# A fused attention and expert layer on 8 cores: both tiles of x load behind the last kv chunk, and idle transposes stand in TensorE's first waits

## The chip, the cores and the metric

One Trainium2 chip, eight cores, one program on each. Each core computes one of the eight sequences, with no exchange between them. The metric is the device time in microseconds of the slowest core. A profile is one execution of the same program; it records every core, and its page is that of the slowest.

## The reference

```python
# per core: x [256, 1024], ctx_4096 [256, 1024]
def layer(x, ctx):
    ln = layernorm(x)                                 # no scale, no shift
    hidden = concat([ctx, ln], axis=0)                # 512 keys
    q = (ln @ Wq.T)                                   # 16 heads of 96
    k = hidden @ Wk.T; v = hidden @ Wv.T              # 4 kv heads of 96
    out = softmax(q k^T / sqrt(96)) v                 # 4 query heads share a kv head
    x = x + tanh(g_xattn) * (out @ Wo.T)
    h = layernorm(x)
    shared = relu(h @ up_w)**2 @ down_w
    moe = (h @ fc1_w @ expert_w) * sum(top2(h @ gate_w)) @ fc2_w
    return x + tanh(g_ffn) * layernorm(shared + moe, ln_gamma, ln_beta)
```

All is float32. The kernel gives each product to TensorE as three products of parts: every operand is split into a rounded part (hi) and the remainder (lo), and hi·hi, hi·lo and lo·hi are summed.

## The kernel before

The work is one long list of steps (`steps_main`), which TensorE runs in order; ScalarE (ACT) rounds the hi parts and reads banks, VectorE (DVE) and GpSimd (POOL) subtract to get the lo parts, and SyncE (SP) issues nearly all transfers on one queue in the order in which they are written. The engines wait for each other by semaphores only.

The change touches the opening of the program:

- **The context's keys and values.** The combined weight of keys and values comes in eight chunks (`kvA` 0 to 7, 128 rows each, called units 0 to 7 in the loads, tiles `w_st` and `kv_st`). The context comes in five parts, `c_st`; part 4 serves chunks 6 and 7. For each chunk TensorE multiplies key columns (L1211) and value columns (L1220) in three parts, hi·hi, hi·lo, lo·hi. The third part needs the unit's lo, `kvw_lo`, which GpSimd makes for units 2 to 7 (L740), key columns first and then value columns.
- **x.** It comes as two tiles of 128 rows, `rows`, by `load_x(0)` and `load_x(1)`. For each tile VectorE takes the statistics (L894, L824, L826), ScalarE a guess of the inverse deviation by Ln and Exp (`guess_rstd`, L583, L585), VectorE one Newton step and the shift (L832, L834, L838), and ScalarE writes the normalised rows `xn` (`normalise`, L595). TensorE transposes them, four 128x128 blocks to a bank (`ln1T`, L1115); ScalarE copies each bank as hi and VectorE subtracts for lo, into `x_parts` (`x_split`).
- **What follows.** The step `("vB", 0)`, values of the first tile of x, is the first to read `x_parts` (its first matmul is the first L1087 of the program). It begins only when VectorE has released the first half's bank. The second tile of x is transposed inside it, behind its fourth and sixth row blocks (`RIDERS`).
- **The clock.** `keep_busy` runs transposes of the identity into bank 7, whose results nobody reads; `WARM` = 15 of them stand at the very start.

In the order before, SP issues unit 4, x tile 0, unit 5, context part 4, units 6 and 7, x tile 1. `ln1T` of the first tile stands between chunks 6 and 7. ScalarE takes the first tile's guess between units 4 and 5, and VectorE takes its statistics ahead of context part 4.

Of the kernel before, what the change touches and what calls it, by code (L numbers as in the profile page):

```python
# [37 lines left out]
KC = DIM // P  # L38
# [28 lines left out]
PRING = 6  # L67
LO_EARLY = 3
WARM = 15
TRING = 4  # L70

LO_DVE = [U_KV, U_KV + 1, UNITS - 1]
# [9 lines left out]
def steps_main():  # L82
    s = []
    for kc in range(KC):
        s += [("kvA", kc)]
        s += [("ln1T", 0, half) for half in range(2)] if kc == KC - 2 else []
    s += [("vB", 0)] + [("kB", t) for t in range(HT)] + [("vB", 1)]
    s += [("q", 0, t) for t in range(HT)] + [("q", 1, 0), ("q", 1, 1)]
    for i in range(SLOTS + 1):
# [201 lines left out]
def layer_kernel(nc, x, ctxT, g_x, g_f, w_kv, w_q, w_o, w_fc1, w_exp, w_up, w_down, w_gate, gamma, beta, out):  # L291
    ctx = ExitStack()
    with ctx:
# [203 lines left out]
        def _(sp):  # L497
# [23 lines left out]
            load_unit(3)  # L521
            load_ctx(3)
            load_unit(4)
            load_x(0)
            load_unit(5)
            load_ctx(4)
            load_unit(6)
            load_unit(7)
            load_x(1)
            sp.dma_start(gate_st[:, :, :], w_gate).then_inc(gate_loaded, 16)  # L530
            for u in range(U_Q, UNITS):
# [15 lines left out]
        def _(act):  # L547
# [79 lines left out]
            split_w(3)  # L627
            split_c(3)
            split_w(4)
            guess_rstd(0)  # L630
            split_w(5)
            split_w(6)
            normalise(0, False)
            split_w(7)
            for half in range(2):
                x_split(("ln1T", 0, half), x1_hi)
            normalise(1)
# [148 lines left out]
        def _(dve):  # L786
# [101 lines left out]
            split_w(1)  # L888
            split_c(2)
            split_c(3)  # L890
            for tt in range(TT):
                dve.wait_ge(x_loaded[tt], 16)
                for h in range(2):
                    op = v_.bn_stats(bn[:, tt, h, :], rows[:, tt, h * HALF:(h + 1) * HALF])  # L894
                statistics(tt, op)
                if tt == TT - 1:
                    for half in range(2):
                        x_split(("ln1T", 0, half), x1_hi)
                inverse(tt)
                if tt == 0:  # L900
                    split_c(4)
            for half in range(2):
                x_split(("ln1T", 1, half), x1_hi)
            for t in range(HT):
# [177 lines left out]
        def _(pe):  # L1082
# [88 lines left out]
            for s in STEPS:  # L1171
                kind, u = s[0], unit_of(s)
                if kind == "kvA":
# [6 lines left out]
                    if first:  # L1180

                        for part, (wp, cp) in enumerate(parts):
                            if part == 0:
                                pe.wait_ge(keys_hi, 1)
                                pe.wait_ge(c_hi_done, 1)
                            else:
                                pe.wait_ge(c_ready if part == 1 else keys_lo, 1)
                            for t in range(HT):
                                mm(bank[BANK["kA", t][0]][:, 0:SEQ], wp[:, t * P:(t + 1) * P], cp[:, 0, :],
                                   start=part == 0, stop=False)  # L1190
                        pe.wait_ge(w_hi_done, 1)
                    for part, (wp, cp) in enumerate(parts):
                        start, stop = first and part == 0, final and part == 2
                        if part == 0:
                            if C_PART[kc] == len(C_PARTS) - 1:
                                pe.wait_ge(last_c_hi, 1)
                            else:
                                pe.wait_ge(c_hi_done, C_PART[kc] + 1)
                            if U_KV + kc in KEYS_FIRST:
                                pe.wait_ge(key_cols_hi, kc)  # L1200
                            else:
                                pe.wait_ge(w_hi_done, kc + 1)
                        elif part == 1:
                            pe.wait_ge(c_ready, C_PART[kc] + 1)
                        elif U_KV + kc in LO_DVE:
                            unit_split(pe, U_KV + kc)
                        else:
                            pe.wait_ge(key_cols_lo, kc - 1)
# [205 lines left out]
```

## Time and profile before

| | |
|---|---|
| median of 3 runs | 301.71 us (301.19 to 331.78) |
| the profiled execution's own time | 300.36 us |
| its span, slowest core (core 2) | 298.5 us |
| spans of all cores | 296.3 to 298.5 us |
| TensorE busy, core 2 | 286.2 us (96%) |
| VectorE, ScalarE, GpSimd busy | 157.5 (53%), 169.7 (57%), 207.0 us (69%) |
| granted clock, mean | 0.992 to 0.996 |

The span runs from the first to the last instruction of a core; the execution's own time is 1.9 us above the longest span. One of the three timed runs is far above the others; the sums below stand against the profiled execution. The busy time of TensorE counts matmuls as records show them, with modelled ends, so that 96% says that it seldom waits and not that it is at its peak. In a timeline row, the bracket holds the idle time of that engine just ahead of the row and who ended it.

### The profile page before, as it was taken

What the parts mean: (1) busy time and instruction counts of PE and PEld (TensorE: products, weight loads), DVE (VectorE), ACT (ScalarE), POOL (GpSimd) and SP (SyncE); (2) the same over time, 40 slices, a digit from 0 to 9 for tenths busy, and PEclk for the clock granted to TensorE, in tenths of its full rate; (3) what the DMA queues carried; (4) which work ended last, traced back from release to release, by engine and by line L of the source; (5) the groups of instructions that cost most, each with busy time, mean ns of one, the idle gap of its engine ahead of it and who ended that gap; (6) DMA issues with size and microseconds to landing.
All of it is one profiled execution on the core that took longest, in us unless ns stands there. A gap on an engine that the chain in (4) does not pass through costs nothing.

```text
span 298.5 us, 4249 instructions; the slowest of 8 cores (296.3 to 298.5 us)
## 1 busy us (share of the span) xinstructions
PE 286.2 (96%) x1571; PEld 245.9 (82%) x1571; DVE 157.5 (53%) x282; ACT 169.7 (57%) x283; POOL 207.0 (69%) x113
## 2 busy tenths in 40 slices
PE   6889999999999999999999999999999999999990
PEld 6779999988988988778888878898888888888780
DVE  4365434874675976976454623597676500000375
ACT  3555695477768788988651561636655653344200
POOL 0366085769788799983979332488899899998600
PEclk9999999999999999999999999999999999999998
DMA  6995025540141042352446084144555666776003
GB/s 158 305 322 205 3 84 156 183 143 33 39 142 51 21 143 70 103 180 72 141 141 210 20 265 141 66 151 146 204 172 186 208 201 220 217 217 200 3 23 120
DMA packets 13509, 42.26 MB, mean 142 GB/s; under 512 B 1840, under 2 KB 3120, under 8 KB 13488
## 3 DMA queue, kind: packets, MB, share of 16 engines
q1 hardware_dynamic: 13200, 41.98, 43.7%
q8 instruction: 13, 0.21, 0.3%
q14 instruction: 8, 0.07, 0.1%
q10 hardware_dynamic: 288, 0.00, 0.0%
HBM read 40.93 MB, written 1.05 MB: 141 GB/s over the span
## 4 chain that ended last, share of the span: by engine, by line
PE 83%; POOL 5%; DMA 4%; DVE 3%; ACT 2%; SPq 2%; issue 1%; DVEq 0%
PE bank L1087 16%; PE bank L1089 16%; PE bank L1088 16%; PE bank L1093 10%; PE bank L1094 5%; DMA rows<-in_x 4%; PE bank L1126 2%; PE bank L1312 2%; PE bank L1326 2%; PE bank L1314 2%; PE bank L1313 2%; PE bank L1327 2%; PE bank L1328 2%; POOL p_lo L740 2%; POOL w_lo L740 2%; PE bank L1115 1%
## 5 line engine op out<-in xcount | busy, mean ns | idle before, releaser
L740 POOL TENSOR_TENSOR w_lo<-w_st,w_hi 128x1024 fp32r<-128x1024 f32 x57 | 138.0, 2438 | 46.2 <-ACT w_hi L548 46.2
L548 ACT ACTIVATE w_hi<-w_st 128x1024 fp32r<-128x1024 f32 x57 | 59.5, 1052 | 22.9 <-PE bank L1089 19.4
L1093 PE MATMUL bank<-x_parts,w_hi 128*128 128x512 f32 x128 | 45.8, 402 | 0.0
L1094 PE MATMUL bank<-x_parts,w_lo 128*128 128x256 f32 x128 | 35.9, 281 | 0.0
L740 POOL TENSOR_TENSOR p_lo<-t,p_hi 128x512 fp32r<-128x512 f32 x24 | 30.7, 1290 | 4.3 <-ACT p_hi L681 4.2
L1093 PEld LDWEIGHTS bank<-x_parts,w_hi 128*128 128x128 f32 x128 | 24.1, 188 | 6.1 <-POOL w_lo L740 0.3
L1087 PE MATMUL bank<-x_parts,w_hi 128*128 128x256 f32 x96 | 27.3, 285 | 0.0
L1088 PE MATMUL bank<-x_parts,w_hi 128*128 128x256 f32 x96 | 27.1, 282 | 0.0
L1089 PE MATMUL bank<-x_parts,w_lo 128*128 128x256 f32 x96 | 27.1, 282 | 0.0
L931 DVE TENSOR_REDUCE row_max<-bank 128x1 f32<-128x512 f32 x32 | 21.6, 690 | 8.6 <-PE bank L1126 8.1
L1094 PEld LDWEIGHTS bank<-x_parts,w_lo 128*128 128x128 f32 x128 | 24.2, 189 | 0.0
L797 DVE TENSOR_TENSOR extra_lo<-w_st,extra_hi 128x1024 fp32r<-128x1024 f32 x1 | 2.6, 2575 | 40.1 <-ACT extra_hi L548 40.1
L1087 PE MATMUL bank<-w_hi,h_hi 128*128 128x512 f32 x60 | 23.3, 389 | 0.0
L1088 PE MATMUL bank<-w_lo,h_hi 128*128 128x512 f32 x60 | 23.3, 389 | 0.0
L1089 PE MATMUL bank<-w_hi,h_lo 128*128 128x512 f32 x60 | 23.3, 389 | 0.0
L1088 PEld LDWEIGHTS bank<-x_parts,w_hi 128*128 128x128 f32 x96 | 18.3, 191 | 0.6
L724 ACT ACTIVATE bank<-t 128x256 f32<-128x256 f32 x16 | 6.2, 389 | 21.8 <-DVE t L1044 21.8
L1087 PEld LDWEIGHTS bank<-x_parts,w_hi 128*128 128x128 f32 x96 | 18.3, 191 | 0.2
L1089 PEld LDWEIGHTS bank<-x_parts,w_lo 128*128 128x128 f32 x96 | 18.3, 191 | 0.0
L678 ACT ACTIVATE t<-bank 128x512 f32<-128x512 f32 x24 | 14.4, 598 | 6.5 <-PE bank L1314 6.3
L1044 DVE TENSOR_REDUCE t<-bank 128x256 f32<-128x512 f32 x16 | 11.0, 690 | 12.6 <-PE bank L1094 12.5
L548 ACT ACTIVATE q_hi<-bank 96x256 fp32r<-96x256 f32 (+1 forms) x24 | 9.1, 380 | 13.9 <-PE bank L1089 13.8
(196 smaller groups left out, 716.0 us busy)
## 6 DMA issues: line engine op xcount, KB each, us to landing
w_st<-in_w_down SPq DMA_DIRECT2D x20, 512.0 KB, 4.1
w_st<-in_w_up SPq DMA_DIRECT2D x16, 512.0 KB, 3.4
w_st<-in_w_q SPq DMA_DIRECT2D x12, 512.0 KB, 3.4
w_st<-in_w_o SPq DMA_DIRECT2D x12, 512.0 KB, 3.3
w_st<-in_w_fc SPq DMA_DIRECT2D x4, 512.0 KB, 3.3
kv_st<-in_w_kv SPq DMA_DIRECT2D x4, 384.0 KB, 12.3
w_st<-in_w_kv SPq DMA_DIRECT2D x3, 384.0 KB, 7.8
rows<-in_x SPq DMA_DIRECT2D x2, 512.0 KB, 12.4
```

What stands on the lines that cost most here:

```text
L548: copy = lambda o, i_: nc.scalar.activation(o, i_, ACT.Copy)
L678: nc.scalar.activation(t32[:, k % TRING, :], bank[b][:, :], ACT.Exp, scale=SCALE)
L724: nc.scalar.activation(bank[b][:, 0:SEQ], t32[:, n % TRING, 0:SEQ], ACT.Relu).then_inc(relu_done, 1)
L740: return nc.gpsimd.tensor_tensor(out_, x32, hi.bitcast(F32), ALU.subtract)
L931: v_.reduce_max(row_max[:, tt * GROUP + h:tt * GROUP + h + 1], bank[b][:, :], AX.X).then_inc(read[b], 1)
L1044: v_.reduce_sum(tile, bank[b][:, :].rearrange("p (a s) -> p s a", a=2), AX.X).then_inc(sum_done, 1)
L1087: mm(out_, w, m, start=first, stop=False)
L1088: mm(out_, w, ml, start=False, stop=False)
L1089: return mm(out_, wl, m, start=False, stop=final)
L1093: mm(bank_.rearrange("p (a s) -> p a s", a=2), w, parts, start=first, stop=False)
L1094: return mm(bank_[:, 0:SEQ], wl, parts[:, 0, :], start=False, stop=final)
L1126: mm(bank[b][:, :], q_hi[g % 2][0:HD, h, tt * P:(tt + 1) * P], k_hi[0:HD, g, :, :].rearrange("p c s -> p (c s)"), start=True, stop=True).t ...
```

## The change

SP issues both tiles of x behind unit 7. ScalarE takes the first tile's statistics guess and its normalisation behind unit 7, and VectorE takes them behind context part 4. TensorE transposes the first tile behind chunk 7, where before it did so ahead of it. Fourteen transposes of the identity are added in three places: 5 ahead of the value columns of chunk 0, 4 ahead of their third part, 5 ahead of chunk 1. No arithmetic on data is changed.

```diff
--- before.py
+++ after.py
@@ -67,6 +67,7 @@
 PRING = 6
 LO_EARLY = 3
 WARM = 15
+FILL = {"value_hi": 5, "value_lo": 4, "chunk_1": 5}
 TRING = 4
 
 LO_DVE = [U_KV, U_KV + 1, UNITS - 1]
@@ -83,7 +84,7 @@
     s = []
     for kc in range(KC):
         s += [("kvA", kc)]
-        s += [("ln1T", 0, half) for half in range(2)] if kc == KC - 2 else []
+        s += [("ln1T", 0, half) for half in range(2)] if kc == KC - 1 else []
     s += [("vB", 0)] + [("kB", t) for t in range(HT)] + [("vB", 1)]
     s += [("q", 0, t) for t in range(HT)] + [("q", 1, 0), ("q", 1, 1)]
     for i in range(SLOTS + 1):
@@ -521,11 +522,11 @@
             load_unit(3)
             load_ctx(3)
             load_unit(4)
-            load_x(0)
             load_unit(5)
             load_ctx(4)
             load_unit(6)
             load_unit(7)
+            load_x(0)
             load_x(1)
             sp.dma_start(gate_st[:, :, :], w_gate).then_inc(gate_loaded, 16)
             for u in range(U_Q, UNITS):
@@ -627,11 +628,10 @@
             split_w(3)
             split_c(3)
             split_w(4)
-            guess_rstd(0)
             split_w(5)
             split_w(6)
-            normalise(0, False)
             split_w(7)
+            normalise(0)
             for half in range(2):
                 x_split(("ln1T", 0, half), x1_hi)
             normalise(1)
@@ -888,6 +888,7 @@
             split_w(1)
             split_c(2)
             split_c(3)
+            split_c(4)
             for tt in range(TT):
                 dve.wait_ge(x_loaded[tt], 16)
                 for h in range(2):
@@ -897,8 +898,6 @@
                     for half in range(2):
                         x_split(("ln1T", 0, half), x1_hi)
                 inverse(tt)
-                if tt == 0:
-                    split_c(4)
             for half in range(2):
                 x_split(("ln1T", 1, half), x1_hi)
             for t in range(HT):
@@ -1188,9 +1187,14 @@
                             for t in range(HT):
                                 mm(bank[BANK["kA", t][0]][:, 0:SEQ], wp[:, t * P:(t + 1) * P], cp[:, 0, :],
                                    start=part == 0, stop=False)
+                        keep_busy(NBANK - 1, FILL["value_hi"])
                         pe.wait_ge(w_hi_done, 1)
                     for part, (wp, cp) in enumerate(parts):
                         start, stop = first and part == 0, final and part == 2
+                        if first and part == 2:
+                            keep_busy(NBANK - 1, FILL["value_lo"])
+                        elif kc == 1 and part == 0:
+                            keep_busy(NBANK - 1, FILL["chunk_1"])
                         if part == 0:
                             if C_PART[kc] == len(C_PARTS) - 1:
                                 pe.wait_ge(last_c_hi, 1)
```

SyncE, from the fifth load on, before. `kv_st` are units 4 to 7, `c_st` the context, `rows` the tiles of x:

```order
L507 DMA c_st<-in_ctxT 128x2x256
L503 DMA kv_st<-in_w_kv 128x768
L510 DMA rows<-in_x 128x1024
L503 DMA kv_st<-in_w_kv 128x768
L507 DMA c_st<-in_ctxT 128x2x256
L503 DMA kv_st<-in_w_kv 128x768 x2
L510 DMA rows<-in_x 128x1024
L530 DMA gate_st<-in_w_gate 128x64
```

and after:

```order
L508 DMA c_st<-in_ctxT 128x2x256
L504 DMA kv_st<-in_w_kv 128x768 x2
L508 DMA c_st<-in_ctxT 128x2x256
L504 DMA kv_st<-in_w_kv 128x768 x2
L511 DMA rows<-in_x 128x1024 x2
L531 DMA gate_st<-in_w_gate 128x64
```

The first tile of x moves back past units 5 to 7 and context part 4; the second keeps its place.

ScalarE, from the split of context part 3 on, before. `kvw_hi` are units 4 to 7, `rstd` the guess, `xn` the normalised rows, `x_parts` the hi copy of the transposes:

```order
L548 ACTIVATE c_hi<-c_st 128x512
L548 ACTIVATE kvw_hi<-kv_st 128x384 x2
L583 ACTIVATE rstd_106<-mv,eps 128x1
L585 ACTIVATE rstd_106<-rstd_106 128x1
L548 ACTIVATE kvw_hi<-kv_st 128x384 x2
L548 ACTIVATE kvw_hi<-kv_st 128x768
L595 ACTIVATE xn<-rows,shift,rstd 128x512 x2
L548 ACTIVATE kvw_hi<-kv_st 128x768
L548 ACTIVATE x_parts<-bank 128x4x128 x2
```

and after:

```order
L549 ACTIVATE c_hi<-c_st 128x512
L549 ACTIVATE kvw_hi<-kv_st 128x384 x4
L549 ACTIVATE kvw_hi<-kv_st 128x768 x2
L584 ACTIVATE rstd_106<-mv,eps 128x1
L586 ACTIVATE rstd_106<-rstd_106 128x1
L596 ACTIVATE xn<-rows,shift,rstd 128x512 x2
L549 ACTIVATE x_parts<-bank 128x4x128 x2
```

The splits of units 5, 6 and 7 no longer stand behind anything of x, and no unit's split stands between the guess and the copy of the transposes.

TensorE around the first tile's transposes (`bank<-ident,xn`), before. The rows ahead are chunk 6's third part, those behind it chunk 7:

```order
L1211 MATMUL bank<-c_hi,kvw_lo 128x256 x3
L1220 MATMUL bank<-kvw_lo,c_hi 128x384 x2
L1115 MATMUL bank<-ident,xn 128x128 x8
L1211 MATMUL bank<-c_hi,kvw_hi 128x256 x3
L1220 MATMUL bank<-kvw_hi,c_hi 128x384 x2
L1211 MATMUL bank<-c_lo,kvw_hi 128x256 x3
L1220 MATMUL bank<-kvw_hi,c_lo 128x384 x2
L1211 MATMUL bank<-c_hi,kvw_lo 128x256 x3
L1220 MATMUL bank<-kvw_lo,c_hi 128x384 x2
L1087 MATMUL bank<-kvw_hi,x_parts 128x384
```

and after:

```order
L1215 MATMUL bank<-c_lo,kvw_hi 128x256 x3
L1224 MATMUL bank<-kvw_hi,c_lo 128x384 x2
L1215 MATMUL bank<-c_hi,kvw_lo 128x256 x3
L1224 MATMUL bank<-kvw_lo,c_hi 128x384 x2
L1114 MATMUL bank<-ident,xn 128x128 x8
L1086 MATMUL bank<-kvw_hi,x_parts 128x384
```

Nothing stands any more between the transposes and the first matmul that reads their split.

## Rows read from the trace of the kernel before

**Rows 1.** Page, the TensorE clock over the span in 40 slices:

```profile
PEclk9999999999999999999999999999999999999998
```

**Rows 2.** Cores view: span and mean granted clock of three cores:

```profile
core 0: 296.7 us, clock 0.993
...
core 2: 298.5 us, clock 0.996
...
core 7: 297.3 us, clock 0.996
```

**Rows 3.** Timeline, the first matmul on x of cores 0, 2 and 7:

```profile
26.35 0.34 PE L1087 MATMUL bank<-kvw_hi,x_parts 128*128 128x384 f32 x1
...
28.45 0.34 PE L1087 MATMUL bank<-kvw_hi,x_parts 128*128 128x384 f32 x1
...
27.12 0.34 PE L1087 MATMUL bank<-kvw_hi,x_parts 128*128 128x384 f32 x1
```

**Rows 4.** Timeline of core 2: start, length, engine, operation, [idle before, releaser]:

```profile
16.13 2.15 POOL L740 TENSOR_TENSOR kvw_lo<-kv_st,kvw_hi 128x384 fp32r<-128x384 f32 x2 [0.24 <-ACT kvw_hi L548]
...
17.79 1.29 DVE L894 BATCH_NORM_STATS2 bn<-rows 128x6 f32<-128x512 f32 x2 [1.36 <-DMA rows<-in_x]
...
18.34 0.62 PE L1220 MATMUL bank<-kvw_lo,c_hi 128*128 128x384 f32 x2
...
19.36 0.29 ACT L583 ACTIVATE rstd<-mv,eps 128x1 f32<-128x1 f32 x1 [2.88 <-DVE mv L824]
...
19.79 0.92 ACT L548 ACTIVATE kvw_hi<-kv_st 128x384 fp32r<-128x384 f32 x2
...
20.38 6.51 POOL L740 TENSOR_TENSOR kvw_lo<-kv_st,kvw_hi 128x384 fp32r<-128x384 f32 x6 [2.09 <-ACT kvw_hi L548]
...
20.44 0.59 PE L1211 MATMUL bank<-c_hi,kvw_hi 128*128 128x256 f32 x3 [1.48 <-ACT kvw_hi L548]
```

**Rows 5.** Timeline of core 2, unit 4 landed to x tile 1 landed:

```profile
15.53 0.94 ACT L548 ACTIVATE kvw_hi<-kv_st 128x384 fp32r<-128x384 f32 x2 [0.30 <-DMA kv_st<-in_w_kv]
...
20.55 0.22 DVE L838 TENSOR_SCALAR shift<-mv,rstd 128x1 f32<-128x1 f32 x1
...
21.79 1.51 ACT L595 ACTIVATE xn<-rows,shift,rstd 128x512 f32<-128x512 f32 x2
...
23.25 1.29 DVE L894 BATCH_NORM_STATS2 bn<-rows 128x6 f32<-128x512 f32 x2 [0.16 <-DMA rows<-in_x]
```

**Rows 6.** Windows view of core 2: busy by engine, clock, DMA share, GB/s:

```profile
15.50:23.30 7.80, 6.16 (x42) 5.62 (x41) 5.63 (x11) 4.53 (x10) 5.47 (x6) 1.00 0.97 324
```

**Rows 7.** Timeline of core 0, from its last chunks to the split of x:

```profile
18.26 6.52 POOL L740 TENSOR_TENSOR kvw_lo<-kv_st,kvw_hi 128x384 fp32r<-128x384 f32 x6 [0.60 <-ACT kvw_hi L548]
...
22.90 0.62 PE L1220 MATMUL bank<-kvw_lo,c_hi 128*128 128x384 f32 x2
...
23.36 1.03 PE L1115 MATMUL bank<-ident,xn 128*128 128x128 f32 x8
...
24.15 0.60 PE L1211 MATMUL bank<-c_hi,kvw_hi 128*128 128x256 f32 x3
...
24.73 1.29 DVE L797 TENSOR_TENSOR x_parts<-bank,x_parts 128x512 fp32r<-128x512 f32 x2 [1.45 <-ACT x_parts L548]
```

**Rows 8.** Timeline of core 7, GpSimd:

```profile
19.04 6.52 POOL L740 TENSOR_TENSOR kvw_lo<-kv_st,kvw_hi 128x384 fp32r<-128x384 f32 x6 [0.37 <-ACT kvw_hi L548]
```

**Rows 9.** Timeline of core 2, TensorE: its opening transposes and two early waits:

```profile
1.53 3.46 PE L1106 MATMUL bank<-ident 128*128 128x128 f32 x15 [1.53 <-POOL ident L752]
...
7.30 0.59 PE L1220 MATMUL bank<-kvw_hi,c_hi 128*128 128x384 f32 x2 [0.76 <-ACT kvw_hi L548]
...
12.02 0.60 PE L1211 MATMUL bank<-c_hi,kvw_hi 128*128 128x256 f32 x3 [0.36 <-ACT kvw_hi L548]
```

**Rows 10.** Timeline and windows of core 2, last matmul and clock:

```profile
290.95 0.39 PE L1089 MATMUL bank<-extra_hi,h_lo 128*128 128x512 f32 x1
...
296.00:298.40 2.40, 0.00 (x0) 0.00 (x0) 0.00 (x0) 0.00 (x0) 0.00 (x0) 0.50 0.59 219
```

## The prediction

> **What bounds the kernel now.** I read the spans of the cores first, then the opening of the slowest core in the order of time, then the same stretch on two others, because the metric is a maximum over cores. The page's clock row shows one full level from the second slice to the last but one [rows 1], and TensorE is busy almost throughout, so a time can only come out of the places where TensorE stands. The cores end at 296.7, 298.5 and 297.3 us [rows 2]; they start their first matmul on x at 26.35, 28.45 and 27.12 us [rows 3]. The differences are 270.35, 270.05 and 270.18 us. So all that lies behind that matmul takes the same 270.2 us on every core, and a core's span is decided in its first 28 us. The change touches nothing behind that point except by time, so the question is only when the first matmul on x starts.
>
> In core 2's opening the reader is to see one chain [rows 4]. x tile 0 lands at 17.79; VectorE's statistics follow; ScalarE stood 2.88 us waiting for them, and only behind its Ln at 19.36 does it split unit 5 at 19.79, though nothing in that row waits for a transfer. TensorE had ended chunk 4 at 18.96 and stands 1.48 us until that split. GpSimd stands as well, from 18.28 (16.13 + 2.15) to 20.38. That stall is real on core 2, but on core 0 GpSimd lost only 0.60 us there and on core 7 only 0.37 us [rows 7, 8].
>
> **The change part by part.**
>
> *The stall ahead of chunk 5* goes: unit 5 is queued ahead of x, so its landing is earlier by x tile 0's transfer, and ScalarE's guess is behind all splits. What is late next is GpSimd. It takes 6.51 us for the lo parts of units 5 to 7, 2.17 us each [rows 4]. On core 2 it can start at 18.28 instead of 20.38 and is done with unit 7 at 18.28 + 6.51 = 24.8. From the end of a unit's lo to the end of its chunk on TensorE I take core 0's: GpSimd ends the second of its three units at 18.26 + 2/3 of 6.52 = 22.61, and the transposes behind that chunk start at 23.36 [rows 7], 0.75 us later. So chunk 7 ends at 25.55 on core 2. On core 0 it is 18.26 - 0.60 + 6.52 + 0.75 = 24.95, on core 7 19.04 - 0.37 + 6.52 + 0.75 = 25.95.
>
> *The split of x's first tile is uncovered.* Before, chunk 7 stood between the transposes and their first reader. On core 0 the transposes start at 23.36, chunk 7 at 24.15, and VectorE's two lo parts at 24.73, the first of them done after half of 1.29 us, at 25.4 [rows 7]. A wake-up of TensorE on top is 0.15 us (GpSimd's unit 4 ended at 18.28, its second reader could not start before 18.34, so 0.05 to 0.2). So the reader may start 2.2 us behind the start of the transposes. The transposes themselves are 0.8 us of that, and were paid before too. Newly exposed are 1.4 us on every core. Nothing covers them: the next step on TensorE is the reader itself. The bounds are 1.2 (no wake-up and the second group of transposes ahead of the first half's need) and 1.9 us (the halves come apart, see next).
>
> *x tile 0 comes later.* Its transfer moves behind units 5 to 7 and context part 4, into the slot just ahead of x tile 1. Core 2 had unit 4 at 15.53 and x tile 1 at 23.25 [rows 5]; 2.49 MB of this kernel's own queue lie between, at 324 GB/s of traffic [rows 6]. x tile 1's own 0.52 MB are 1.6 us at that rate, so tile 0 now lands at 21.7. Bounds: 21.3 and, if the two tiles land together, 23.25. Behind it: statistics to the start of the shift 20.55 - 17.79 = 2.76 us, shift 0.22, both normalisations 1.51 [rows 4, 5], which makes 26.2. Then ScalarE, which can copy the first half only when both normalisations are written, 0.6 us, and VectorE's 0.65 with two wake-ups of 0.15: 27.75. So on core 2 the two paths end together: 25.55 + 2.2 = 27.75 by GpSimd and TensorE, 27.75 by x. With the second half of the transposes in ScalarE's way once, I take 27.9.
>
> The Trainium skill, "DMA: Bandwidth & Descriptors", section on queues, rings and completion order, says that each DMA engine consumes the descriptors of one issuing queue in ring order while completions need not keep it. By ring order alone tile 0 lands one transfer ahead of tile 1, as I take it; by the freedom of completion it may land with tile 1. The landings of rows 5 are in the order of issue, so the trace agrees with the first.
>
> *The fourteen idle transposes.* The fifteen at the start took 3.46 us, 0.23 each at the low level [rows 9]; eight at the full level took 0.79, 0.10 each [rows 7]. Fourteen are 1.4 to 3.2 us. They lie in TensorE's waits: 0.76 us ahead of 7.30 and 0.36 ahead of 12.02 on core 2 [rows 9]. What does not fit delays TensorE in chunks 0 to 2 by up to 1 us. From chunk 4 on GpSimd sets the pace (its units take 2.17 us) and its start is set by the landing of unit 2, so the delay is absorbed. On the path: 0, with 0.3 us as the upper bound on a core where TensorE has no slack before chunk 7. A gain is bounded by the low level's share of the opening: were it to rise a microsecond earlier, 0.5 us of work is gained in front of a wait that ends by transfer, hence 0.
>
> *VectorE's context part 4 ahead of the statistics, and SP:* context part 4 lands well ahead of chunk 6's start, as before; nobody is queued behind VectorE's wait for it that could run earlier. SP's two issues change places and no semaphore of the later loads hangs on x. The second tile of x keeps its slot. Its guess stands behind the first tile's copies, as before, and its normalised first half is written some 2.15 us behind the first matmul on x, where its transposes stand 2.6 us behind. Cost 0, but the slack is only 0.4 us where it was 1.5.
>
> **The sum.** First matmul on x, after against before: core 0, 24.95 + 2.2 = 27.15 against 26.35, 0.8 later. Core 2, 27.9 against 28.45, 0.55 earlier. Core 7, 25.95 + 2.2 = 28.15 against 27.12, 1.0 later. The mean core loses, the slowest core loses its stall, and the slowest is now core 7: 28.15 + 270.2 = 298.35 against 298.5. So -0.15 us on the profiled execution, 300.36 to 300.2. The median shown, 301.71, is 1.35 us above that execution, with the same composition, so the forecast is 301.6 us: no change that a measurement can tell from none, for which I take 2% (6 us).
>
> **The rivals.**
>
> *A, the stall was the whole story, and the tail is short.* If executions often have a core like core 2, and x lands early enough, the slowest core gains 1.48 us and up to 0.4 more of GpSimd's gap, and pays little because the halves of the split overlap. For it: the metric is a maximum, and core 2 was the maximum. Against: the 1.4 us of the tail are in the rows of every core. It gives 301.7 - 1.5 = 300.2 us.
>
> *B, the tail and the late landing add up: slower.* Place: the slowest core's wait ahead of the first matmul on x. If both tiles land together, tile 0 lands at 23.25 on such a core and the reader starts 6.05 us behind, at 29.3, 0.85 us later than before; on a core that had no stall it is 1.4 us of tail and 0.6 of landing, 2.0 us. It decides when x tile 0 lands later than 27.75 - 6.05 = 21.7. For it: the pieces are all in series now, and transfers were the slowest thing of this stretch (DMA share 0.97 [rows 6]). Against: landings kept their order. It gives 302.6 to 303.7 us, say 303.1.
>
> *C, the clock.* TensorE now stands some 0.3 to 0.8 us ahead of the transposes and 1.2 behind them. If the granted clock fell in that gap, the transposes and the start of x's part would run at 1.2 GHz; a stretch of 3.5 us at that level (as the opening transposes [rows 9]) costs 1.75 us on top of the forecast, 303.4 us. For it: behind the last matmul at 290.95 the clock is seen at half level [rows 10]. Against: that is seen only from 296.0 on, some 5 us later, and the stall of 1.48 us on core 2 left the level as it was [rows 1]. The Trainium skill, "TensorE: Matmul & The Clock Gate", section on oscillation, tells of kernels that fall back to the low level in each wait for a transfer and start each burst cold; that rule speaks against this change, and the rows make it unlikely here.
>
> *D, the stall stays.* If unit 5 itself lands late, TensorE still stands and the tail comes on top: 301.7 + 1.3 = 303.0 us.
>
> **How the numbers follow.** Forecast 0.60, A 0.12, B 0.18, C 0.05, D 0.05. The forecast's own range is 301.0 to 302.4, from the bounds of the tail (1.2 to 1.9 us). To hold 8 in 10 the range reaches to A on one side and to the middle of B and C on the other: 300.2 to 303.5 us. All cases lie within 6 us of 301.71; what is left for more is a landing or a clock far outside the rows, 0.01 for faster and 0.03 for slower.
>
> **What the profile after would show.** Right, if no wait of TensorE ends with `kvw_hi` of unit 5; if GpSimd's six lo parts of units 5 to 7 follow unit 4's with no gap; if x tile 0 lands 1.2 to 2 us ahead of tile 1; if TensorE stands about 1.2 us ahead of the first matmul on x, released by `x_parts` of VectorE; if that matmul starts between 27 and 28.3 us on all cores, closer together than before; and if the span less that start is still 270.2 us. Wrong, if the two tiles land together, if the clock row has a gap behind the first slices, or if the transposes of x's second tile have a wait ahead of them.

## The result and the profile after

The changed kernel takes 301.86 us (median of 22 runs, 300.69 to 336.58) where the kernel before takes 300.99 us (22 runs beside them). The ratio is 1.0031, with a 95% interval of 1.0018 to 1.0045: slower by some 0.9 us. That lies within 2% and within the range of the forecast, but on the other side of the 0.15 us that the sum gave as a gain. That 301.86 is so near to the forecast of 301.6 is luck: the forecast stood on a median of three runs, 301.71, which lies 0.7 us above the median of 22. Ratios and means over runs leave out the executions in which a whole die ran at a lower clock.

The profiled execution took 300.99 us, against 300.36 before. The clock row of the page has the same shape as before [rows 1]:

```profile
PEclk9999999999999999999999999999999999999998
```

The cores view, in answer to [rows 2]. The slowest core is now core 5, which the prediction had not worked out:

```profile
core 0: 297.9 us, clock 0.996
core 1: 298.0 us, clock 0.993
core 2: 297.6 us, clock 0.993
core 3: 297.9 us, clock 0.992
core 4: 298.0 us, clock 0.993
core 5: 299.2 us, clock 0.995
core 6: 298.2 us, clock 0.995
core 7: 297.9 us, clock 0.997
```

The cores are closer together than before (1.6 us between first and last, 2.2 before), but their mean is 298.1 us where it was 297.2. Core 2, the slowest before, is now the earliest but one to start on x. Its timeline, in answer to [rows 3 to 5] (start, length, engine, line, operation, idle time before and what ended it):

```profile
16.13 8.46 POOL L740 TENSOR_TENSOR kvw_lo<-kv_st,kvw_hi 128x384 fp32r<-128x384 f32 x8
...
21.56 1.29 DVE L895 BATCH_NORM_STATS2 bn<-rows 128x6 f32<-128x512 f32 x2 [1.74 <-DMA rows<-in_x]
...
24.57 1.52 ACT L596 ACTIVATE xn<-rows,shift,rstd 128x512 f32<-128x512 f32 x2 [0.92 <-DVE shift L838]
...
25.44 1.36 PE L1114 MATMUL bank<-ident,xn 128*128 128x128 f32 x8
...
26.86 1.36 DVE L797 TENSOR_TENSOR x_parts<-bank,x_parts 128x512 fp32r<-128x512 f32 x2 [0.70 <-ACT x_parts L549]
...
27.61 0.44 PE L1086 MATMUL bank<-kvw_hi,x_parts 128*128 128x384 f32 x1 [0.81 <-DVE x_parts L797]
```

The stall is gone: GpSimd does the eight lo parts of units 4 to 7 in one piece of 8.46 us, where it had stood 2.09 us [rows 4], and on no core does a wait of TensorE end with unit 5. In its place TensorE stands 0.81 us between the transposes and their reader. On the other cores it is the same pair of rows. Core 0 shows it where x was early enough, and the wait is then 1.07 us:

```profile
25.79 1.03 PE L1114 MATMUL bank<-ident,xn 128*128 128x128 f32 x8
...
27.15 1.29 DVE L797 TENSOR_TENSOR x_parts<-bank,x_parts 128x512 fp32r<-128x512 f32 x2 [2.05 <-ACT x_parts L549]
...
27.90 0.44 PE L1086 MATMUL bank<-kvw_hi,x_parts 128*128 128x384 f32 x1 [1.07 <-DVE x_parts L797]
```

Core 6 is one of three (1, 4, 6) on which x is the later one; there TensorE also stands ahead of the transposes:

```profile
22.22 1.29 DVE L895 BATCH_NORM_STATS2 bn<-rows 128x6 f32<-128x512 f32 x2 [2.69 <-DMA rows<-in_x]
...
26.10 1.36 PE L1114 MATMUL bank<-ident,xn 128*128 128x128 f32 x8 [0.79 <-ACT xn L596]
28.26 0.44 PE L1086 MATMUL bank<-kvw_hi,x_parts 128*128 128x384 f32 x1 [0.80 <-DVE x_parts L797]
```

Core 5 is last for a reason that the change does not touch: unit 2 landed late, GpSimd's first lo part started at 13.45, where the mean over the cores is 11.95, and all behind it is shifted:

```profile
27.14 1.03 PE L1114 MATMUL bank<-ident,xn 128*128 128x128 f32 x8
...
29.25 0.44 PE L1086 MATMUL bank<-kvw_hi,x_parts 128*128 128x384 f32 x1 [1.07 <-DVE x_parts L797]
```

From the first matmul on x to the end it is 269.9 to 270.3 us on every core, as before.

### The profile page after: what moved, and what is told of

It is laid out like the page before. It is cut to its first block, busy times and chain, and to the rows that moved or that the text cites. A ratio compares the mean times of both kernels' runs of the same rounds, so it can differ in the third digit from the quotient of the medians.

```text
span 299.2 us, 4277 instructions; the slowest of 8 cores (297.6 to 299.2 us)
## 1 busy us (share of the span) xinstructions
PE 287.6 (96%) x1585; PEld 247.6 (83%) x1585; DVE 157.8 (53%) x282; ACT 170.2 (57%) x283; POOL 207.1 (69%) x113
## 3 DMA queue, kind: packets, MB, share of 16 engines
HBM read 40.93 MB, written 1.05 MB: 140 GB/s over the span
## 4 chain that ended last, share of the span: by engine, by line
PE 86%; POOL 4%; DMA 3%; DVE 2%; ACT 2%; issue 1%; SPq 1%; DVEq 0%
PE bank L1086 16%; PE bank L1087 16%; PE bank L1088 16%; PE bank L1092 10%; PE bank L1093 5%; DMA w_st<-in_w_kv 3%; PE bank L1224 2%; PE bank L1125 2%; PE bank L1215 2%; PE bank L1316 2%; PE bank L1330 2%; PE bank L1317 2%; PE bank L1318 2%; PE bank L1331 2%; PE bank L1332 2%; POOL p_lo L740 2%
## 5 line engine op out<-in xcount | busy, mean ns | idle before, releaser
L1086 PE MATMUL bank<-x_parts,w_hi 128*128 128x256 f32 x96 | 27.3, 285 | 0.0
L1093 PEld LDWEIGHTS bank<-x_parts,w_lo 128*128 128x128 f32 x128 | 24.2, 189 | 0.0
L549 ACT ACTIVATE q_hi<-bank 96x256 fp32r<-96x256 f32 (+1 forms) x24 | 9.1, 380 | 13.9 <-PE bank L1088 13.7
## 6 DMA issues: line engine op xcount, KB each, us to landing
rows<-in_x SPq DMA_DIRECT2D x2, 512.0 KB, 11.6
```

The lines of the kernel that those rows point to most:

```text
L549: copy = lambda o, i_: nc.scalar.activation(o, i_, ACT.Copy)
L1086: mm(out_, w, m, start=first, stop=False)
L1093: return mm(bank_[:, 0:SEQ], wl, parts[:, 0, :], start=False, stop=final)
```

## The experiments

Each kernel was timed against the kernel before on the same chip. Beside the ratio, which goes by the slowest core, the table has the change of the mean span of the eight cores, with twice its standard error: it does not depend on which core happens to be last. It is taken against 89 runs of the kernel before, on the two chips of the experiments together, whose mean core span is 296.92 us and whose slowest core is at 298.32 us in the mean. The two chips differ by 0.2 us in it: against the runs on its own chip alone, e1_no_fill stands at +0.99, e3_tail_only at +1.38, e9_context_first at -0.20 and e12_changed at +0.77, and no kernel moves by more than 0.13 us. The last column counts the cores of these runs whose mean granted clock was 0.9865 or less; of the kernel before it is 16 of 712.

| kernel | ratio, 95% interval | mean core, us | slowest core, us | low clock |
|---|---|---|---|---|
| e1_no_fill | 1.0043 (1.0020 to 1.0067) | +0.90 ± 0.24 | +1.01 | 4 of 88 |
| e2_fill_only | 0.9996 (0.9977 to 1.0015) | -0.01 ± 0.16 | -0.25 | 0 of 96 |
| e3_tail_only | 1.0058 (1.0032 to 1.0083) | +1.28 ± 0.17 | +1.54 | 1 of 64 |
| e4_x_late_only | 1.0085 (1.0055 to 1.0114) | +1.87 ± 0.21 | +2.33 | 9 of 48 |
| e5_unblock | 0.9980 (0.9959 to 1.0001) | -0.07 ± 0.14 | -0.13 | 2 of 96 |
| e6_hi_first | 0.9991 (0.9969 to 1.0013) | +0.32 ± 0.19 | -0.02 | 0 of 96 |
| e7_unblock_fill | 1.0000 (0.9976 to 1.0024) | +0.09 ± 0.20 | +0.05 | 0 of 88 |
| e8_gap_fill | 1.0043 (1.0017 to 1.0069) | +1.37 ± 0.18 | +1.49 | 2 of 96 |
| e9_context_first | 0.9983 (0.9968 to 0.9998) | -0.07 ± 0.14 | -0.38 | 2 of 96 |
| e10_hi_first_x_mid | 1.0005 (0.9987 to 1.0024) | +0.19 ± 0.12 | +0.14 | 1 of 96 |
| e11_in_chunk_7 | 0.9993 (0.9975 to 1.0010) | +0.03 ± 0.18 | -0.11 | 0 of 96 |
| e12_changed | 1.0030 (1.0003 to 1.0057) | +0.90 ± 0.21 | +1.29 | 4 of 88 |

**The changed kernel without its idle transposes** (e1_no_fill). Against the changed kernel:

```diff
-FILL = {"value_hi": 5, "value_lo": 4, "chunk_1": 5}
+FILL = {"value_hi": 0, "value_lo": 0, "chunk_1": 0}
```

> The changed kernel with its fourteen idle transposes taken out and all else kept. Theory T1 (the uncovered split of x's first tile is the price; the idle transposes lie in waits): as the changed kernel, 0.7 to 1.1 us over the kernel before; the first matmul on x starts at 28.0 us in the mean of the cores. Theory T2 (the idle transposes push TensorE's chunks back by up to a microsecond, and nothing gives it back): 0.0 to 0.5 us over the kernel before, start at 27.3 us.

It took 301.23 us. Its mean core is 0.90 us above the kernel before, and so is that of the changed kernel run again on a chip (e12_changed): the idle transposes are worth nothing here that the runs can tell. The two stand on two chips, so this alone tells it to some 0.3 us.

**The idle transposes alone** (e2_fill_only), in the kernel before; the three calls stand where the change has them:

```diff
+FILL = {"value_hi": 5, "value_lo": 4, "chunk_1": 5}
...
+                        keep_busy(NBANK - 1, FILL["value_hi"])
...
+                        if first and part == 2:
+                            keep_busy(NBANK - 1, FILL["value_lo"])
+                        elif kc == 1 and part == 0:
+                            keep_busy(NBANK - 1, FILL["chunk_1"])
```

> The kernel before with only the fourteen idle transposes added. T1: no change, 0.0 us +- 0.2, first matmul on x at 27.1 us in the mean of the cores as before. T2: 0.4 to 0.9 us slower, start at 27.5 to 28.0 us.

It took 299.80 us, -0.01 us in the mean core. From the other side it is again 0, on one chip and within 0.16 us, so the cost of the change lies in its other part.

**The transposes moved alone** (e3_tail_only): x loads where it did before, and only the order on TensorE changes.

```diff
-        s += [("ln1T", 0, half) for half in range(2)] if kc == KC - 2 else []
+        s += [("ln1T", 0, half) for half in range(2)] if kc == KC - 1 else []
```

> The kernel before with only the transposes of x's first tile moved behind chunk 7; x loads early, as before, no idle transposes. T1: 1.1 to 1.4 us slower, with a wait of 1.1 us ahead of the first matmul on x, ended by VectorE, and start at 28.3 us in the mean: more than the whole change, which also takes the stall ahead of chunk 5 away. Theory T3 (the late landing of x is the price, not the uncovered split): within 0.3 us of the kernel before.

It took 301.55 us, and 1.28 us more in the mean core. Core 2's TensorE shows the two costs beside each other, the stall ahead of chunk 5, which stayed, and the uncovered split, which is new:

```profile
20.28 0.59 PE L1211 MATMUL bank<-c_hi,kvw_hi 128*128 128x256 f32 x3 [0.83 <-ACT kvw_hi L548]
...
27.43 1.04 PE L1115 MATMUL bank<-ident,xn 128*128 128x128 f32 x8
29.54 0.44 PE L1087 MATMUL bank<-kvw_hi,x_parts 128*128 128x384 f32 x1 [1.07 <-DVE x_parts L797]
```

So the 1.4 us of the prediction for the tail is confirmed by an edit that does nothing else. And what the late load of x, with its later statistics and guess, gives back can now be read off: 1.28 less the 0.90 of e1_no_fill, about 0.4 us, known to ± 0.3.

**The late load alone** (e4_x_late_only): the changed kernel without idle transposes, and with the transposes of x ahead of chunk 7, where they were before.

```diff
-        s += [("ln1T", 0, half) for half in range(2)] if kc == KC - 1 else []
+        s += [("ln1T", 0, half) for half in range(2)] if kc == KC - 2 else []
```

> The changed kernel with the transposes put back between chunks 6 and 7 and without idle transposes: only the loads, statistics and guess of x are late. T1: chunk 7 covers the split again and the stall ahead of chunk 5 is gone, so 0.3 to 0.6 us faster than before, unless TensorE waits for the normalised rows ahead of chunk 7. T3: that wait is 1 to 2 us on the mean core (the chain from x's landing at 21.3 to the normalised rows at 25.2 and 25.9 us, where chunk 6 ends at 23.4), and the kernel is 0.5 to 1.0 us slower than before, start at 28.0 us.

It took 302.75 us, the slowest of all. TensorE has done chunk 6 and waits for x with chunk 7 queued behind the wait: 0.66 to 3.92 us, by core. On core 5 the timeline reads:

```profile
26.45 1.76 PE L1114 MATMUL bank<-ident,xn 128*128 128x128 f32 x8 [3.92 <-ACT xn L596]
27.86 0.99 PE L1215 MATMUL bank<-c_hi,kvw_hi 128*128 128x256 f32 x3
28.65 0.84 PE L1224 MATMUL bank<-kvw_hi,c_hi 128*128 128x384 f32 x2
...
31.33 0.34 PE L1086 MATMUL bank<-kvw_hi,x_parts 128*128 128x384 f32 x1
```

The groups of chunk 7 take 0.84 us each where they take 0.51 us on core 0. The windows view of core 5 says why. A row holds the stretch and its length, busy time and count of TensorE's matmuls, its weight loads, VectorE, ScalarE and GpSimd, then the granted clock, the DMA share and GB/s:

```profile
22.00:26.00 4.00, 0.53 (x3) 0.22 (x2) 2.80 (x8) 0.92 (x3) 2.39 (x4) 1.00 0.84 311
26.00:28.00 2.00, 1.50 (x9) 1.27 (x9) 1.23 (x5) 1.70 (x3) 0.00 (x0) 0.81 0.45 182
28.00:30.00 2.00, 2.00 (x10) 2.00 (x10) 1.58 (x4) 0.98 (x3) 0.00 (x0) 0.50 0.07 29
30.00:31.00 1.00, 1.00 (x7) 1.00 (x7) 0.28 (x2) 0.65 (x1) 0.00 (x0) 0.66 0.00 0
31.00:33.00 2.00, 2.00 (x14) 2.00 (x13) 0.00 (x0) 0.88 (x2) 0.00 (x0) 1.00 0.00 0
```

The work behind the wait starts at the full level; then the granted clock falls to 0.50, which is 1.2 GHz, and TensorE is busy for it throughout. In windows of 0.5 us the fall lies 0.8 us behind the end of the wait here, 1.4 us on core 1 and 0.3 us on core 6. From the transposes to the first matmul on x it takes 4.88 us here, 4.83 on core 1 (wait of 1.86 us) and 4.67 on core 6 (2.34 us), where it takes 3.3 us on the five others. Three of these kept the full level behind waits as long: core 2 2.01, core 0 2.98 and core 3 3.06 us. So a wait of about 2 to 4 us cost 1.5 us more on three cores of eight, and its length alone does not tell which. The Trainium skill, "TensorE: Matmul & The Clock Gate", section on oscillation, describes bursts that start at the low level behind each wait for data. This trace bears that out in part: on cores 1, 5 and 6 the level fell, but only after the burst had begun at 1.00, and on cores 0, 2 and 3 it did not fall.

**Idle transposes ahead of that wait** (e8_gap_fill): e4_x_late_only, with

```diff
                 elif kind in ("ln1T", "ln2T"):
+                    if s == ("ln1T", 0, 0):
+                        keep_busy(NBANK - 1, 10)
                     transpose_rows(s)
```

> The kernel with late x and the transposes between chunks 6 and 7 (2.5 us slower, a mean core clock below 0.989 on 18 of 48 cores), with ten idle transposes in the wait ahead of them. Theory T4 (part of its time is TensorE's clock, which falls to the low level in a wait of 2 to 4 us): no or few cores below 0.989, and the mean span 298.0 us, that of the 30 cores whose clock stayed up, instead of 298.8. Rival (the clock is chance, or the wait alone counts): as many low cores, 298.8 us.

It took 301.34 us, 0.5 us less in the mean core than without them (+1.37 where it was +1.87). No core of the profile has the low level there. Core 6, whose clock had fallen to 0.50 in e4_x_late_only, now reads:

```profile
22.00:24.00 2.00, 1.91 (x16) 1.64 (x14) 1.38 (x6) 0.50 (x2) 2.00 (x3) 1.00 0.97 345
24.00:26.00 2.00, 0.86 (x6) 0.62 (x7) 1.75 (x5) 1.73 (x3) 0.51 (x2) 1.00 0.94 291
26.00:28.00 2.00, 2.00 (x17) 2.00 (x16) 1.49 (x3) 1.37 (x4) 0.00 (x0) 1.00 0.50 201
28.00:30.00 2.00, 2.00 (x14) 2.00 (x14) 0.49 (x3) 1.40 (x2) 0.00 (x0) 1.00 0.02 6
```

The low level on three cores of eight at 1.5 us each is 0.56 us in the mean, which is what came back. Part of it in this profile is chance, since x landed at 20.5 us in the mean where it had landed at 21.4, so that the waits were shorter; but the runs say the same: 18 of 48 cores had a mean clock below 0.989 in e4_x_late_only, 9 of 96 here, and 44 of 712 in the kernel before. The other 1.4 us of e4_x_late_only is then the wait itself.

**The stall ahead of chunk 5 taken away, the transposes left under chunk 7** (e5_unblock). Against the kernel before, on SP and on ScalarE:

```diff
-            load_x(0)
             load_unit(5)
+            load_x(0)
             load_ctx(4)
...
-            guess_rstd(0)
             split_w(5)
+            guess_rstd(0)
             split_w(6)
```

> The kernel before with two moves only: x's first tile loads behind unit 5 instead of ahead of it, and its guess on ScalarE stands behind the split of unit 5. The transposes stay between chunks 6 and 7, no idle transposes. Theory T1 (the whole gain of the change is the wait ahead of chunk 5, worth 0.4 us in the mean of the cores, 297.82 - 298.21 from the two runs with the uncovered split): 0.3 to 0.5 us faster than before in the mean span of the cores, if x's first tile, landing some 1.3 us later at 17.6, leaves its normalised rows ready when chunk 6 ends at 23.5. Rival: the stall only moves to the next unit (the guess now stands ahead of unit 6) and nothing is gained.

It took 299.79 us, -0.07 ± 0.14 us in the mean core: nothing. No wait ends with unit 5 any more, but all eight cores now wait at chunk 6: one of them 0.44 us for unit 6, seven for context part 4, which VectorE splits behind the statistics of x. Core 0, TensorE:

```profile
22.82 0.62 PE L1211 MATMUL bank<-c_hi,kvw_hi 128*128 128x256 f32 x3 [1.73 <-DVE c_hi L811]
24.24 0.62 PE L1211 MATMUL bank<-c_lo,kvw_hi 128*128 128x256 f32 x3 [0.45 <-DVE c_lo L797]
```

and the engine that it waits for:

```profile
19.45 1.29 DVE L894 BATCH_NORM_STATS2 bn<-rows 128x6 f32<-128x512 f32 x2 [3.26 <-DMA rows<-in_x]
...
21.66 0.27 DVE L832 TENSOR_SCALAR newt<-rstd,half_var 128x1 f32<-128x1 f32 x1 [0.48 <-ACT rstd L585]
...
22.34 0.42 DVE L811 CAST c_hi<-c_st 128x512 fp32r<-128x512 f32 x1
```

GpSimd's gap moved too, from unit 5 to unit 6, whose split now stands behind the guess and whose load behind x. On core 0 it is

```profile
22.36 4.61 POOL L740 TENSOR_TENSOR kvw_lo<-kv_st,kvw_hi 128x384 fp32r<-128x384 f32 x4 [2.11 <-ACT kvw_hi L548]
```

and 1.0 us in the mean of the eight cores. So this run moves the stall and does not take it away. The instruction that blocked ScalarE now blocks VectorE: whatever stands behind x in a queue waits for its landing. Core 0 of this profile also lost its clock behind the waits of 1.73 and 0.45 us (0.75 from 24 to 26 us, 0.50 from 26 to 28), and its first matmul on x starts at 30.34, where the other seven have 26.9 in the mean. Adding the idle transposes to it (e7_unblock_fill, the edits of e2_fill_only and e5_unblock together) changes nothing:

> The two moves on loads and guess together with the fourteen idle transposes. T1: 0.4 to 0.6 us faster than the kernel before in the mean span, no core below a mean clock of 0.990 (without idle transposes 11 of 192 cores of the kernel before were, with them none of 96), and the best version so far. Rival: idle transposes cost TensorE once the stalls are gone, and this one is 0.3 us slower than the two moves alone.

It took 300.46 us, +0.09 ± 0.20 us in the mean core.

**The first value group takes all hi parts of x ahead of all lo parts** (e6_hi_first), in the changed kernel. So its first sixteen matmuls wait for ScalarE's copies alone, and VectorE's lo parts are made beside them. It sums in another order, and takes the hi parts of the weights in two passes.

```diff
+                    if s == ("vB", 0):
+                        b = when_free(s)
+                        for kc in range(KC):
+                            if kc % 4 == 0:
+                                pe.wait_ge(x1_hi, kc // 4 + 1)
+                            wh, wl = split_slot(True, U_KV + kc), split_slot(False, U_KV + kc)
+                            for w_ in (wh, wl):
+                                mm(bank[b][:, 0:KV * HD], x_hi[:, kc, 0:P], w_[:, KW:KVW],
+                                   start=kc == 0 and w_ is wh, stop=False)
+                        for kc in range(KC):
+                            if kc % 4 == 0:
+                                when_read(pe, ("ln1T", 0, kc // 4))
+                            op = mm(bank[b][:, 0:KV * HD], x_lo[:, kc, 0:P],
+                                    split_slot(True, U_KV + kc)[:, KW:KVW], start=False, stop=kc == KC - 1)
...
```

> The changed kernel with the first reader of x taken apart: all products with the hi parts of x first, which wait for ScalarE's copy alone, then those with the lo parts. It changes the order of summation in this product only. T1 (the uncovered split is the price, VectorE's 0.69 us and a wake-up a part of it): first matmul on x 1.4 us behind the start of the transposes instead of 2.1, and 0.6 to 0.8 us faster than the changed kernel, so 0.1 to 0.4 us over the kernel before. Rival (TensorE would stand at the next point anyway, the second tile's transposes): same as the changed kernel.

It took 300.12 us. Core 1, TensorE:

```profile
25.95 1.03 PE L1114 MATMUL bank<-ident,xn 128*128 128x128 f32 x8
27.23 0.45 PE L1239 MATMUL bank<-kvw_hi,x_parts 128*128 128x384 f32 x1 [0.25 <-ACT x_parts L549]
```

The reader stands 1.28 us behind the transposes instead of 2.13, and the mean core gains 0.6 us on the changed kernel (+0.32 against +0.90). From there to the end it takes 270.5 us in the mean, 0.4 more than before. So 0.8 of the 1.4 us of uncovered tail was the wait for VectorE's lo part, and another order of the sum has it back.

**Two refinements of it, and the load behind the context.** e10_hi_first_x_mid is e6_hi_first with x tile 0 loaded ahead of unit 7:

```diff
             load_unit(6)
-            load_unit(7)
             load_x(0)
+            load_unit(7)
```

> The changed kernel with the hi products of the first reader ahead of the lo ones, and x's first tile loaded ahead of unit 7 instead of behind it. T1 (with hi first, what is left over the kernel before is 0.25 us of wait for ScalarE and 0.2 to 1.3 us of wait for the normalised rows on five of eight cores): the second goes, the mean span is 0.3 to 0.5 us below hi first alone (297.24), level with the kernel before. Rival: unit 7's later landing stalls GpSimd and chunk 7 instead, no gain.

It took 300.20 us, +0.19 ± 0.12 us in the mean core (+0.07 against the runs on its own chip): about level with the kernel before. e11_in_chunk_7 is that kernel with the transposes issued inside chunk 7, ahead of its last part, instead of behind it:

```diff
+                        if final and part == 2:
+                            transpose_rows(("ln1T", 0, 0))
+                            transpose_rows(("ln1T", 0, 1))
```

> As the last, with x's first transposes ahead of chunk 7's third part, which then covers 0.7 us of the split. T1 (cover is worth what it hides): the 0.25 us wait for ScalarE goes, but TensorE meets the transposes 0.7 us earlier and may stand there; between 0.4 us faster and level with the last one. Rival: 0.3 us slower by the wait for the normalised rows.

It took 299.80 us, +0.03 ± 0.18 us: the changed kernel's loss is undone, and no more. e9_context_first is the kernel before with x behind unit 5 and context part 4, ScalarE's guess behind the split of unit 6 and its normalisation behind that of unit 7, and VectorE's context part 4 ahead of the statistics; the transposes stay under chunk 7:

```diff
-            load_x(0)
             load_unit(5)
             load_ctx(4)
+            load_x(0)
...
-            guess_rstd(0)
             split_w(5)
             split_w(6)
-            normalise(0, False)
+            guess_rstd(0)
             split_w(7)
+            normalise(0, False)
...
             split_c(3)
+            split_c(4)
...
-                if tt == 0:
-                    split_c(4)
```

> The kernel before with x's first tile loaded behind unit 5 and context part 4, VectorE's context part 4 ahead of the statistics, and ScalarE's guess behind the splits of units 5 and 6; transposes between chunks 6 and 7, no idle transposes. The two moves alone gained nothing because VectorE's context part 4 then stood behind the statistics (waits of 0.4 to 2.2 us ahead of chunk 6 on seven of eight cores). T1 (each wait in this stretch is an engine's order): those waits go, a wait for the normalised rows of up to 0.5 us comes ahead of chunk 7, and the mean span is 0.2 to 0.4 us below that of the kernel before. Rival (the stall only moves again): 0.0 to 0.5 us above it.

It took 299.75 us, 0.9983 of the kernel before: the only interval that ends below 1, by a hair, which one of twelve may do by chance; the mean core says -0.07 ± 0.14 us, and -0.20 against the runs on its own chip. A gain is not shown, and at most it is some 0.5 us. TensorE's stalls are gone on five cores and came again one unit later on three, here on core 1, where unit 6, now behind x on the queue, was split only at 21.00 behind 3.53 us of waiting for its transfer:

```profile
21.98 0.60 PE L1210 MATMUL bank<-c_hi,kvw_hi 128*128 128x256 f32 x3 [1.85 <-ACT kvw_hi L548]
```

**The changed kernel again** (e12_changed), on the same chip as the last three:

> The changed kernel once more, on the chip of the other experiments, for its mean span over the cores. T1 (uncovered split 1.4 us, 0.4 us of it given back by the stall, idle transposes nothing): 0.9 to 1.1 us over the kernel before in the mean span, and up to 1.2 in the slowest core, with one core in thirty below a mean clock of 0.989. Rival (the idle transposes cost or give more than 0.3 us in this order): outside 0.7 to 1.3 us.

It took 301.22 us, 1.0030: the loss of the main measurement, on another chip. In 4 of 11 runs its slowest core was one of the four with a low clock.

## Why the sum came out on the wrong side

The starts on all eight cores, as means in us, from the timelines of the profiled executions. The changed kernel has three of them (the one above, e1_no_fill and e12_changed), the kernel before two (with e2_fill_only). The row of e5_unblock has the core with the fallen clock in it:

| | GpSimd's first lo part | its last one ends | transposes | first matmul on x |
|---|---|---|---|---|
| before, 16 cores | 11.4 | 25.3 | 23.8 | 26.8 |
| e3_tail_only | 11.5 | 25.5 | 26.1 | 28.2 |
| changed, 24 cores | 11.7 | 24.5 | 25.7 | 27.8 |
| e4_x_late_only | 11.3 | 24.2 | 25.3 | 29.2 |
| e5_unblock | 11.6 | 25.4 | 24.2 | 27.3 |
| e9_context_first | 11.3 | 24.9 | 23.6 | 26.7 |

*Right: what the change does.* The stall goes, the eight lo parts follow each other, x tile 0 lands on core 2 at 21.56 (21.7 was said; when tile 1 lands cannot be read, since VectorE is busy with tile 0 until it takes it up without a wait), the reader stands 2.11 to 2.17 us behind the start of the transposes (2.2), the rest takes 270 us as before, and no transposes of x's second tile wait. The tail of 1.4 us was measured by itself: 1.28. The idle transposes at 0: measured from both sides. The first matmul on x starts within 27 to 28.3 us on seven cores; core 5, at 29.25, falls outside.

*Wrong: the step from three cores of one execution to the slowest core of all.* "The mean core loses, the slowest core loses its stall", with "the same composition" in the median: so 298.35, on core 7, against 298.5, on core 2. The starts of that sum were 27.15, 27.9 and 28.15 us on cores 0, 2 and 7; they came at 27.90, 27.61 and 27.85, each of them shifted by when unit 2 happened to land, and the slowest core was a fourth. The mean core did lose, by 0.90 us. But the slowest core lost too, by 1.0 us in e1_no_fill and 1.3 in e12_changed, in the mean over runs. Core 2 was the slowest of one execution because it had drawn a stall of 2.09 us there. The mean of GpSimd's gap ahead of unit 5 over the 16 cores of the two profiles with the order before is 0.86 us. In the second of them the slowest core is core 1, with a gap of 0.85 and the latest landing of unit 2; in the three of the changed kernel the slowest had a late unit 2 as well (GpSimd's first lo part at 13.45, 12.81 and 13.39 us, where the 24 cores lie between 10.3 and 13.5). A change in the order of what comes later takes nothing from such a core but its own stall, which is mostly short. So the stall must be priced by its mean over the cores. By the table GpSimd's stretch from first to last lo part shrinks from 13.9 to 12.8 us: 1.05 us, and not the 2.1 of core 2.

*And less than that comes back.* In e3_tail_only, which keeps the gap, the transposes follow the end of GpSimd by 0.6 us; in the changed kernel by 1.13. On 8 of the 24 cores x is later than chunk 7 and TensorE waits 0.2 to 1.0 us for it; that is 0.2 us in the mean. Where x is in time it is 0.84 on most cores (0.75 had been taken from core 0): with no gap left, GpSimd is no longer what TensorE waits for at the end. On core 0 of the changed kernel its last wait for GpSimd is at 21.11, and chunks 6 and 7 run back to back. So 0.5 of the 1.05 us is spent again ahead of the transposes, and the runs put the rest at 0.4 ± 0.3 us. The right sum for the mean core is +1.3 for the tail, -1.05 for the gap, +0.5 for x and TensorE's own pace, which makes +0.75; the runs say +0.90 ± 0.2. (The last column of the table moves by 1.0, of which 0.3 is that unit 2 landed later in these executions.) The term that was mis-sized is thus the stall: 0.4 us net, where the core that decided the sum was credited 2.1 us of GpSimd's gap.

*The rivals.* A, that the stall was all and the tail short, is refuted by e3_tail_only: the tail costs 1.3 us in the mean core, with a wait of 1.07 or 1.08 us on every core. What the stall by itself is worth no run shows, since e5_unblock and e9_context_first move it in part to unit 6; the 0.4 us are what remained of it here. B named the right sign and the right place, the wait for x added to the tail; but not by its mechanism, since B wants tile 0 at 23.25, together with tile 1, and it landed between 20.50 and 22.22. That is later than its 21.7 us on four cores, and on three of them TensorE waited for it. Over three profiles it decides on a third of the cores, and costs 0.2 us in the mean instead of 2. D is refuted: no unit 5 in any wait. C, the clock, is not what sets the changed kernel's time, since the loss of 0.9 us in the mean core is there in the profiled execution, whose cores have mean clocks of 0.992 to 0.997 (0.992 to 0.996 before), and since the cores above 0.9865 alone, before and after, show +0.84 us in e1_no_fill and +0.79 in e12_changed. But its argument against, that 1.48 us of standing had left the level alone, did not reach as far as it was stretched: e4_x_late_only shows it falling behind waits of 1.9 to 3.9 us. C's price of 1.75 us is near the 1.4 to 1.6 us that a fall cost on three cores there, but its source is not sound: while the opening transposes of [rows 9] took 0.23 us each, the windows view of that core has the granted clock at 1.00, so that their low level is argued from the duration and not shown.

*What stays open.* Which of the waits of about 2 us make the clock fall. And 0.15 us between the sum above and the runs, which is within their error; some 0.1 of it may be single cores at a lower mean clock (15 of 336 in the changed kernel and e1_no_fill, 16 of 712 in the kernel before), which lay at 300.4 us in the first 22 runs of the changed kernel where the others lie at 298.5.

## What to carry to other kernels

A stall read on the slowest core of one profiled execution is a selected sample: before it is credited to the metric, read the same gap on all cores, of more than one execution if there are, and take its mean, and price the added cost, which every core pays, in full. A step that is made later loses both the work that hid it and the slack of its input, so count from the end of the last cover to the first reader, and ask on which cores the input is now the last to come. And with engines that work in order, taking a late tile out of one queue hands its wait to the next: here it went from ScalarE to VectorE and from unit 5 to unit 6. Only with x behind all units, or ahead of the last alone (e10_hi_first_x_mid), did TensorE, behind 15 us, wait no more than 0.3 us for a unit, and then it can be x that comes last.

## What was not expected of the hardware

The clock fell at waits not much longer than the 1.48 us that had left it alone (1.86 us on core 1 of e4_x_late_only), and not only in front of x. In e1_no_fill TensorE stood 2.11 us on core 2 ahead of its first value group, and then had 6 us of full work at the low level:

```profile
6.00:8.00 2.00, 0.00 (x1) 0.04 (x1) 0.00 (x0) 0.67 (x2) 0.00 (x0) 0.92 0.89 235
8.00:14.00 6.00, 6.00 (x21) 5.47 (x22) 2.54 (x4) 3.35 (x8) 1.19 (x2) 0.50 0.97 296
14.00:16.00 2.00, 2.00 (x15) 2.00 (x14) 1.20 (x1) 1.57 (x4) 2.00 (x3) 0.87 1.10 340
```

That core started on x at 29.13, 1.4 us behind the mean of its kernel. But 1.0 us of this is a late unit 2 (GpSimd's first lo part at 12.81, 11.79 in the mean); the low level is at most the other 0.4. Here the level fell within the last 0.4 us of the wait (0.67 from 7.5 to 8.0 us) and the work started low, where in e4_x_late_only it fell 0.3 to 1.4 us behind the end of the wait. So the rows behind a gap must be read for it as well as the gap. And the same loads in the same order land up to 3 us apart from core to core and from run to run (unit 2, by GpSimd's first lo part), which is more than either part of this change is worth.
